# The end of causal linear attention and the token routing of a two-expert layer, rearranged, with 120 products on TensorE whose result nobody reads

## The edit

Four tiles' worth of work moves at the end of the attention. The projections of tiles 7 and 8 go into one bank together, after the loop, and are added to h in one step. The head norm of the last sequence begins in the next to last turn and is interleaved with the other work. The second layernorm of sequences 1 and 2 is computed in one chain, and the normed rows themselves (`x2`) are written by ScalarE instead of VectorE. One part of the weights' low halves (`weights_low(7)`) goes from turn 10 to behind the routing. In the routing, ScalarE clears `xg` instead of GpSimd and writes one half of `colb`; `cole` is computed first and `cola` in three parts, each released as it is ready. TensorE gets 40, 60 and 20 products of 128 x 256 in f16 (`keep_busy`) at three points of the routing; they add into a part of a bank that nothing reads.

```diff
         PT = T - CT
-        rows_at = {CT * b + 8: b for b in range(B - 2)}
+        rows_at = {8: 0}
...
-        low_at = {2: 4, 5: 5, 7: 6, 10: 7}
+        low_at = {2: 4, 5: 5, 7: 6}
...
             pool.wait_ge(s_rank_mm, 1)
-            pool.memset(xg, 0.0).then_inc(s_xg_clear, 1)
             pool.wait_ge(s_xg_clear, 1)
...
-                if 0 <= t - 5 < PT:
+                if 0 <= t - 5 < PT - 2:
                     project(t - 5)
...
-            project(PT - 1)
...
-            def last_project(i):
+            def project_to(place, rows):
                 mm = None
                 for j in range(2):
-                    mm = pe.matmul(bank[4 + i // 2][:, i % 2 * (D + E):(i % 2 + 1) * (D + E)], oT[0:DC + j, i, j, :], wp[0:DC + j, j, :], start=(j == 0), stop=(j == 1))
+                    mm = pe.matmul(place, rows[0:DC + j, j, :], wp[0:DC + j, j, :], start=(j == 0), stop=(j == 1))
                 return mm
 
+            def column(bk, n):
+                return bank[bk][:, n * (D + E):(n + 1) * (D + E)]
+
+            pe.wait_ge(s_atlow_ready, 4 * T)
+            pe.wait_ge(s_t0_free, use0["o", PT - 1] + 1)
+            project_to(column(5, 0), oT[:, (PT - 2) % 2])
+            project_to(column(5, 1), oT[:, (PT - 1) % 2]).then_inc(s_pair_proj, 1)
             pe.wait_ge(s_ohat_ready, B)
-            pe.wait_ge(s_atlow_ready, 4 * T)
             last_outputs_t(0)
             last_outputs_t(1).then_inc(s_last_oT_mm, 1)
             pe.wait_ge(s_last_oT, 1)
-            last_project(0)
-            last_project(1).then_inc(s_last_proj, 1)
+            project_to(column(4, 0), oT[:, 0])
+            project_to(column(4, 1), oT[:, 1]).then_inc(s_last_proj, 1)
             pe.wait_ge(s_ohat_ready, B + 1)
             last_outputs_t(2).then_inc(s_last_oT_mm, 1)
             pe.wait_ge(s_last_oT, 2)
-            last_project(2).then_inc(s_last_proj, 1)
-
-
+            pe.wait_ge(s_t1_free, len(use1))
+            project_to(column(1, 0), oT[:, 2]).then_inc(s_last_proj, 1)
+
+
+            def keep_busy(n):
+
+                for _ in range(n):
+                    pe.matmul(bank[6][:, 256:512], ident16[:], w_half[:, 0, 0, 0:256], start=False, stop=False, skip_group_check=True)
+
+            keep_busy(40)
             pe.wait_ge(s_sel_ready, 1)
             pe.wait_ge(s_ones_ready, 1)
             mv_ = selsum.rearrange("p t e -> p (t e)")
             pe.matmul(bank[0][:, 0:T * E], before[:], mv_, start=True, stop=True)
             pe.matmul(bank[0][:, T * E:2 * T * E], ones[:], mv_, start=True, stop=True).then_inc(s_rank_mm, 1)
 
-            pe.wait_ge(s_onehot_ready, 2)
+            keep_busy(60)
+            pe.wait_ge(s_colb_ready, 2)
             for n in range(2 * T):
+                if n % E == 0:
+                    pe.wait_ge(s_onehot_ready, n // E + 1)
                 mm = pe.matmul(bank[2][:, 0:2 * NSP], cola[:, n, :], colb[:, n, :, :].rearrange("p v j -> p (v j)"), start=(n == 0), stop=(n == 2 * T - 1))
             mm.then_inc(s_src_mm, 1)
 
             pe.wait_ge(s_pb_ready, 1)
             pe.matmul(bank[5][:, 0:T * E], ones[:], pb.rearrange("p t e -> p (t e)"), start=True, stop=True).then_inc(s_imp_mm, 1)
+            keep_busy(20)
 
...
             def rows_high(b):
+                act.wait_ge(s_r2_ready, (1, 2, 2, 3)[b])
+                if b >= 2:
+                    act.wait_ge(s_xlo_ready, 2 * (b - 1))
+                for t in range(b * CT, (b + 1) * CT):
+                    act.activation(x2[:, b % 2, t % CT, :], h[:, t, :], ACT.Identity, bias=nwt[:, 4, t:t + 1], scale=r2[:, t:t + 1]).then_inc(s_x2_ready, 1)
                 act.wait_ge(s_x2_ready, (b + 1) * CT)
                 if b >= 2:
                     act.wait_ge(s_x2_stored[b % 2], 16)
...
-            act.wait_ge(s_t1_full, len(use1))
+            act.wait_ge(s_pair_proj, 1)
             for i, w in ((0, 4 * P), (1, 2 * P)):
                 act.wait_ge(s_last_oT_mm, i + 1)
                 act.activation(oT[0:DC, 2 * i:2 * i + w // (2 * P), :, :].rearrange("p b c n -> p (b c n)"), bank[2 + i][0:DC, 0:w], ACT.Copy).then_inc(s_last_oT, 1)
-            for b in range(B - 2, B):
+            for b in range(1, B):
                 rows_high(b)
             act.wait_ge(s_ls_ready, 1)
             act.activation(ex, ex, ACT.Exp).then_inc(s_ex_ready, 1)
+            act.wait_ge(s_rank_mm, 1)
+            act.activation(xg.rearrange("p k (a n) -> p (k a) n", n=P), ident16[:].unsqueeze(1).broadcast_to([P, 4 * 2 * D // P, P]), ACT.Copy, scale=0.0).then_inc(s_xg_clear, 1)
+            act.wait_ge(s_cole_ready, 1)
+            act.activation(colb[:, :, 0, :], cole, ACT.Copy, scale=row1[:, 0:1]).then_inc(s_colb_ready, 1)
...
-            def second_norm(b):
-
-                t0 = b * CT
-                va, r, nm = nwt[:, 2, 0:CT], r2[:, t0:t0 + CT], nwt[:, 4, 0:CT]
-                n = after(dve.tensor_scalar(va, mv[:, t0:t0 + CT, 1], EPS, None, ALU.add))
-                yield
-                dve.wait_ge(s_step, n)
-                yield from rsqrt_steps(r, va, CT)
-                n = after(dve.scalar_tensor_tensor(out=nm, in0=mv[:, t0:t0 + CT, 0], scalar=-1.0, in1=r, op0=ALU.mult, op1=ALU.mult))
-                yield
-                dve.wait_ge(s_step, n)
-                if b >= 2:
-                    dve.wait_ge(s_xlo_ready, 2 * (b - 1))
-                for cc in range(CT):
-                    dve.tensor_scalar(x2[:, b % 2, cc, :], h[:, t0 + cc, :], r[:, cc:cc + 1], nm[:, cc:cc + 1],
-                                      ALU.mult, ALU.add).then_inc(s_x2_ready, 1)
+            def second_norm(b0, b1):
+
+                ts = slice(b0 * CT, b1 * CT)
+                n_ = (b1 - b0) * CT
+                va, r, nm = nwt[:, 2, 0:n_], r2[:, ts], nwt[:, 4, ts]
+                n = after(dve.tensor_scalar(va, mv[:, ts, 1], EPS, None, ALU.add))
+                yield
+                dve.wait_ge(s_step, n)
+                yield from rsqrt_steps(r, va, n_, sq=nwt[:, 2, T:T + n_])
+                dve.scalar_tensor_tensor(out=nm, in0=mv[:, ts, 0], scalar=-1.0, in1=r, op0=ALU.mult, op1=ALU.mult).then_inc(s_r2_ready, 1)
...
+            def pair_sum():
+
+                ts = slice(PT - 2, PT)
+                dve.wait_ge(s_pair_proj, 1)
+                n = after(dve.tensor_tensor(hr[:, ts, :], bank[5][:, 0:2 * (D + E)].rearrange("p (t d) -> p t d", t=2), hr[:, ts, :], ALU.add))
+                yield
+                dve.wait_ge(s_step, n)
+                for t in range(PT - 2, PT):
+                    n = after(dve.bn_stats(stat[:, t, :], h[:, t, :]))
+                    yield
+                dve.wait_ge(s_step, n)
+                for t in range(PT - 2, PT):
+                    n = after(dve.bn_aggr(mv[:, t, :], stat[:, t, :]))
+                yield
+                dve.wait_ge(s_step, n)
+
+            chain = iter(())
...
-                finish(chain)
                 if t + 1 < T:
                     head_var(t)
+                    if t == T - 2:
+                        chain = head_norm(B - 1, 0, CT - 1)
+                    go_on(chain)
                     if (t + 1) % CT < 2:
                         state_product(t + 1)
+                        go_on(chain)
                     for n in range(2, 4):
                         scores_low(t + 1, n)
+                        go_on(chain)
                 if t >= 5:
-                    finish(tile_sum(t - 5))
+                    together(tile_sum(t - 5), chain)
+                if t != T - 2:
+                    finish(chain)
+                if t == 1:
+                    dve.memset(keep, 1.0)
+                    dve.wait_ge(s_iota_ready, 5)
+                    for k in range(WIN // 2):
+                        n_const = after(dve.memset(pow8[:].rearrange("p (a k) -> p a k", a=2)[:, :, k], float(8 ** k)))
+                    dve.wait_ge(s_step, n_const)
+                    link(dve.memset(keep[:, :, 0:1], 0.0))
...
+            def pair_rows():
+                yield from pair_sum()
+                yield from second_norm(1, B - 1)
 
             head_var(T - 1)
-            chain = head_norm(B - 1, CT - 1, CT)
-            go_on(chain)
-            together(chain, tile_sum(PT - 1))
-            chain = second_norm(B - 2)
-            go_on(chain)
-            go_on(chain)
+            rows = pair_rows()
+            together(head_norm(B - 1, CT - 1, CT), rows)
             width = D + E
             dve.wait_ge(s_last_proj, 1)
-            link(dve.tensor_tensor(hr[:, PT:T - 1, :], bank[4][:, 0:2 * width].rearrange("p (t d) -> p t d", t=2), hr[:, PT:T - 1, :], ALU.add))
+            n_last = after(dve.tensor_tensor(hr[:, PT:T - 1, :], bank[4][:, 0:2 * width].rearrange("p (t d) -> p t d", t=2), hr[:, PT:T - 1, :], ALU.add))
+            go_on(rows)
+            dve.wait_ge(s_step, n_last)
             for t in range(PT, T - 1):
-                go_on(chain)
                 dve.bn_stats(stat[:, t, :], h[:, t, :])
-            finish(chain)
```

(77 more changed lines are left out.)

12 lines of the change are left out of this document (5 added, 7 removed).

## What the kernel has to compute

```python
h = concat([image_attention(x), txt])             # (4, 384, 192): 4 sequences of 3 tiles of 128 tokens
# causal linear attention with 12 heads, on layernorm(h)
kv_states = cumsum(einsum('blhd,blhde->blhde', k_f, v_f) * (1 + gate), axis=1)
out_num = einsum('blhd,blhde->blhe', q_f, kv_states)
out = layernorm_per_head(out_num / den)           # "o" in the kernel
h = h + out @ Wproj + bproj
# the expert layer, on flat = layernorm(h): 1536 tokens, 8 experts, the best 2 of each token
logits = flat @ router_w.T
probs = softmax(logits); topk_probs, topk_idx = top_k(probs, 2)
balance = 1.01 + 0.1 * (probs.sum(axis=0) - 1)    # one number for each expert
w = topk_probs / balance[topk_idx]; w = w / w.sum(-1)
outs = silu(flat @ w1[e].T) @ w2[e].T             # for the two experts e of each token
h = h + (outs * w).sum(over the two)
```

## Baseline

| | before |
|---|---|
| time, median of 3 runs | 347.89 us (347.06 to 350.15) |
| the profiled execution's own time | 346.29 us |
| its span | 344.5 us |
| TensorE busy | 236.7 us (69%) |
| VectorE busy | 227.3 us (66%) |
| ScalarE busy | 168.6 us (49%) |
| GpSimd busy | 117.3 us (34%) |

### Its profile

The page is one execution under the profiler, slowest core; times in us unless marked ns, Lnnn a source line. Parts: engine busy times, 40 slices in busy tenths (PEclk is TensorE's granted clock), DMA queues, the critical chain, the costliest instruction groups (busy, mean ns, idle before and its releaser), DMA issues.

```text
span 344.5 us, 7083 instructions
## 1 busy us (share of the span) xinstructions
PE 236.7 (69%) x2261; PEld 162.1 (47%) x2262; DVE 227.3 (66%) x686; ACT 168.6 (49%) x396; POOL 117.3 (34%) x152
## 2 busy tenths in 40 slices
PE   4868983876764976987957111598889698789600
PEld 3254573453442654765645111266666466467400
DVE  1285586899986476799898998254545545356565
ACT  1355053387789888896820120065444545346201
POOL 4000014145440431212310130745676566646401
PEclk9999986599997699898585555589999999999955
DMA  6990005000000001300001110111121111100076
GB/s 201 295 205 0 3 0 183 1 1 3 0 3 0 2 18 77 94 3 2 10 29 34 34 34 1 57 45 52 43 66 44 41 51 46 44 23 29 18 215 197
DMA packets 13389, 18.99 MB, mean 55 GB/s; under 512 B 3451, under 2 KB 11138, under 8 KB 12850
## 3 DMA queue, kind: packets, MB, share of 16 engines
q1 hardware_dynamic: 10018, 13.90, 13.3%
q0 software_dynamic: 3024, 4.73, 4.4%
q10 hardware_dynamic: 320, 0.01, 0.1%
HBM read 14.69 MB, written 5.41 MB: 58 GB/s over the span
## 4 chain that ended last, share of the span: by engine, by line
PE 33%; DVE 31%; ACT 10%; issue 9%; DMA 6%; another core or an unknown queue 4%; SPq 4%; POOL 1%; DVEq 0%; ACTq 0%; POOLq 0%
PE bank L965 4%; DVE at_half L1444 3%; DMA qk<-in_w1b 3%; PE bank L651 2%; DVE third_place L1394 2%; PE bank L950 2%; DMA v<-y_rows 2%; PE bank L978 2%; DVE wx L1288 2%; PE bank L980 2%; PE bank L979 2%; SPq L424 1%; PE bank L954 1%; PE bank L953 1%
## 5 line engine op out<-in xcount | busy, mean ns | idle before, releaser
L1207 ACT ACTIVATE qk<-bank 128x512 f32<-128x512 f32 x31 | 18.5, 597 | 63.6 <-PE bank L954 44.4
L565 POOL DMA_INDIRECT y_rows<-qk,dst_row x31 | 32.0, 1033 | 33.9 <-DVE qk L1741 17.7
L560 POOL DMA_INDIRECT qk<-x_rows,tok_row x32 | 33.8, 1058 | 24.2 <-DVE tok_row L1702 12.3
L978 PE MATMUL bank<-wx,qk 128*128 x124 | 30.6, 246 | 0.7 <-DVE qk L1735 0.5
L980 PE MATMUL bank<-wx,qk 128*128 x124 | 30.5, 246 | 0.5 <-issue 0.5
L979 PE MATMUL bank<-wx,qk 128*128 x124 | 30.5, 246 | 0.2 <-issue 0.2
L1444 DVE SCALAR_TENSOR_TENSOR at_half<-bank,at_half 128x384 f16<-128x384 f32 x48 | 24.7, 550 | 7.4 <-ACT at_half L1131 7.3
L1729 DVE TENSOR_TENSOR qk<-qk 128x512 f16<-128x512 f32 x31 | 21.7, 701 | 10.0 <-ACT qk L1208 8.6
L1735 DVE COPY qk<-bank 128x512 f16<-128x512 f16 x31 | 13.1, 421 | 22.2 <-PE bank L965 10.3
L1741 DVE TENSOR_SCALAR qk<-bank 128x192 f32<-128x192 f32 x31 | 10.9, 353 | 19.6 <-remote 16.8
L965 PEld LDWEIGHTS bank<-ident,qk 128*128 128x128 f16 x248 | 15.9, 99 | 14.1 <-DVE qk L1729 6.6
(11 more groups left out here) (318 smaller groups left out, 693.3 us busy)
## 6 DMA issues: line engine op xcount, KB each, us to landing
early<-in_w SPq DMA_DIRECT2D x4, 768.0 KB, 4.4
qk<-in_w1a SPq DMA_DIRECT2D x2, 1024.0 KB, 5.6
qk<-in_w1b SPq DMA_DIRECT2D x4, 512.0 KB, 10.3
x_rows<-xr SPq DMA_DIRECT2D x4, 288.0 KB, 2.3
v<-y_rows SPq DMA_DIRECT2D x4, 288.0 KB, 5.1
qk<-y_rows SPq DMA_DIRECT2D x4, 288.0 KB, 5.4
out<-hr SPq DMA_DIRECT2D x4, 288.0 KB, 3.1
at_half<-in_wq SPq DMA_DIRECT2D x1, 704.0 KB
```

The lines of the kernel that those rows point to most:

```text
L560: pool.indirect_dma_start(xg[:, i % 4, :], None, x2_dram, bass.IndirectOffsetOnAxis(ap=tok_row[:, i:i + 1], axis=0), bounds_check=NTOK - 1 ...
L565: pool.indirect_dma_start(y_dram, bass.IndirectOffsetOnAxis(ap=dst_row[:, i:i + 1], axis=0), ye[:, i % 4, :], None, bounds_check=2 * NTOK ...
L978: pe.matmul(o_, actT[:, k, 0, c], w[:, W2H + d:W2H + d + D], start=(m == 0), stop=False)
```

## On the chip

New time over old: 0.967, so faster.

| | before | changed |
|---|---|---|
| time, median of 10 runs | 345.9 us (342.34 to 350.15) | 335.4 us (331.36 to 339.92) |
| ratio to before (95% interval) | 1 | 0.967 (0.9617 to 0.9723) |
| the profiled execution | 346.29 us, span 344.5 us | 338.94 us, span 337.2 us |
| VectorE busy | 227.3 us | 216.2 us |
| head variance of turn 2 to the last projection's sum | 65.7 us | 58.3 us |

A forecast was written before the change was run, and what follows sets the result against it. From 171 to 220 us one serial chain, mostly on VectorE, was taken to bound the kernel, with TensorE mostly waiting. The terms 5.5 + 1.5 + 1.8 + 0.3 + 2.2 - 1.3 gave 10.0 us, so 337.9 us, range 332.5 to 343.

The forecast's parts named there:

- The attention's end: Attention's end: low weights, row writes and norm chain leave VectorE's path, last head norm starts earlier; last sum about 5.5 us sooner.
- The cast of 1.68 us on 8 elements: Routing: the cast lies on GpSimd's clearing of 1.37 us; with the clearing on ScalarE it should shrink by 1.5 us.
- The one-hot matrices: Routing: splitting the 3.36 us comparison so products run beside it, and moving 0.6 us to ScalarE, gives about 1.8 us.
- Row writes removed between selection and ranks: Routing: VectorE's row writes no longer stand between selection and ranks, which gives 0.3 us.
- The fillers' clock: Start of expert tiles: fillers have the clock up, ten wide products come 0.22 instead of 0.43 us apart; 2.2 us back.
- 1.3 us lost behind the first 40: Routing: 40 fillers take 8.5 us at low clock, selection about 5; 1.3 us charged for waiting rank products, if clock rises.
- The sum: Whole kernel: 5.5 + 1.5 + 1.8 + 0.3 + 2.2 - 1.3 = 10.0 us gained, so 337.9 us.

## Afterwards

### Why the prediction was right

**The main cause.** The change makes the kernel faster because the serial line through VectorE, ScalarE and TensorE at the end of the attention got 7.4 us shorter (65.7 to 58.3 us from the head variance of turn 2 to the last projection's sum), and the routing behind it 2.7 us (20.0 to 17.3 us). That is 10.1 us of the 10.5 us between the medians, 345.9 and 335.4 us. With the routing as before and no fillers, the attention's part alone kept its 58.3 us, and the kernel took 336.78 us, ratio 0.972 (0.957 to 0.987) to the kernel before on that chip. The 120 fillers bring no share of the gain that the whole times show: without them the changed kernel took 331.31 us (ratio 0.966 (0.957 to 0.976), where the changed kernel has 0.967), and added alone to the kernel before they gave 1.009 (1.003 to 1.014). In the routing's 2.7 us they do have 0.8 us: without them it is 18.1 us.

**What the 7.4 us are made of.** The kernel before with only its 12 row writes moved from VectorE to ScalarE had 1.6 us less in this stretch (ratio 0.992), and with one low-weights step of 1.8 us moved behind the routing as well another 1.6 us (ratio 0.984). Beginning the last head norm a turn earlier gave about 1.0 us, and deferring the norm chain of sequence 1, 2.6 us of VectorE's time, gave nothing: even where it was, it ran under TensorE's projections (with it put back: the same 58.3 us, and the routing 0.4 us shorter). The remaining 3.1 us are not taken apart by a run of their own: two projections that go into one bank without a wait for VectorE between them, a last sum that no longer stands behind the norm chain of sequence 2, constants written earlier, and the order inside the turns. Runs with the same code differ by up to 0.9 us in this stretch, with the clock, all of it ahead of the head variance of turn 10; from there on they repeat within 0.03 us, and there the gain is 4.5 us (20.10 to 15.65 us).

**The attention's end, put at 5.5 us.** The mechanism was right and the size too small: 7.4 us. One premise was wrong: TensorE was said to mostly wait from 171 to 220 us, with its clock at half. In the attention's end it was busy for 8.65 of the 12 us from 180 to 192, at the half clock, and from 172 to 178 us the clock was at full. That fits what the run with the norm chain put back shows: the chain runs under TensorE's projections. In absolute time the last sum came 8.6 us sooner, of which 1.2 us lie ahead of turn 2, where the traces differ by up to 5 us anyway.

**The cast of 1.68 us on 8 elements in the routing, said to shrink by 1.5 us because GpSimd's clearing of `xg` lies beside it.** The cast did shrink, to 0.16 us, but not for the clearing alone. With the clearing back on GpSimd and the new order of the one-hot matrices undone, the cast took 0.16 us as well, and the stretch from the last projection's sum to the row list was 19.6 us, against 18.1 us in the changed kernel without fillers; 1.3 us of this lies in the one-hot matrices, and 0.2 us is left for the clearing. What an overlap costs depends on which VectorE instruction falls beside it. Moving only the row writes took the same cast to 0.17 us. What moving the clearing alone would have given in the old order, no run shows.

**The one-hot matrices, put at 1.8 us.** They gave 1.3 us (7.59 to 6.25 us from the slot numbers to the row list).

**Row writes removed between selection and ranks, put at 0.3 us won.** Alone they gave just that: with only the row writes moved, it was 6.46 instead of 6.74 us from the last sum to VectorE's copy of the rank products. What the sum left out is what GpSimd does when its rows come sooner. In the changed kernel it makes the low halves of sequences 1 and 2 during the selection, and VectorE's small instructions are held there (0.93 us for one that took 0.26): from the last sum to the rank products it is 6.21 us instead of 5.25, and to their copy 6.93 instead of 6.74.

**The fillers' clock, put at 2.2 us won for the first wide products, and 1.3 us lost behind the first 40.** Both sizes failed. The first 40 took 6.19 us and ended before the selection did: no loss in this trace, and 0.3 us in another kernel's, where the clock came up later and they took 6.98 us. They even won 0.5 us that the sum did not have, since the rank products ran at the full clock. The last 20 were the ones in the way. The one-hot products ahead of them had kept TensorE busy for 1.24 of 4 us, and then it had 0.55 us of work in 4; the granted clock was 0.50, the 20 took 4.47 us, and the first wide product came 7.11 us after the gather was issued, where without fillers it was 5.66. The products then did run at 0.22 instead of 0.42 us and gave 1.26 us back. From the gather's issue to the first result it is 13.9 us before and after. The Trainium skill, in its page "TensorE: Matmul & The Clock Gate", Part 1, says that the default state is throttled and activity releases the throttle; the traces agree, with 0.50 after the idle stretch and 0.98 behind the last fillers, and they add what the release cost here.

**The sum.** Predicted was a sum of 10.0 us and 337.9 us; measured are 10.5 us between the medians and 335.4 us. Of the 2.5 us between the times, 2.0 come from the base: the sum was taken off 347.89 us, the median of three runs, where ten runs gave 345.9. By the stretches it is 7.4 for the attention's end, less 1.0 for the slower selection, 2.3 from the rank products to the slot numbers (7.14 to 4.81 us), 1.3 for the one-hot matrices, and 0 for the fillers in front of the experts: 10.0 us again, but not term by term. The 2.3 are, but for rounding, 0.3 for the row writes, 0.5 for the rank products at the full clock, and 1.6 for what GpSimd falls beside: the cast 1.5 less, the shift of the tile counts ahead of it 0.7 less (0.88 to 0.17 us), the product behind it 0.6 more. The attention gave 1.9 us more, and the clock's gain, which did not come, had been put at 2.2. Errors of both signs met, and that the total came out to the tenth is luck.

### What to carry to other kernels

When a stage is one serial line over several engines, look for what each engine does in it that nobody waits for, and move that off the line; then ask what runs beside the line afterwards. Handing one bank back and forth between two engines is worth removing even where each wait is short. Fill an idle TensorE to raise its clock only if the fillers end before the work arrives and if matrix products are what that stage waits for. Here the 40 in front of the rank products came near that and won 0.5 us, the last 20 did not, and leaving all out costs nothing that the whole times show.

### What the runs showed of the hardware that was not expected

- Half the TensorE clock cost nothing in some turns and showed in others. In the kernel before, with the clock at 0.50 and TensorE busy for 7.83 of 8 us, turn 8 to turn 9 took 6.26 us; with the row writes moved, the clock was at full, TensorE was busy for 5.70 of 8 us, and it took the same 6.26 us. But from turn 7 to turn 10 the changed kernel's order took 15.4 to 15.5 us in four traces in which the clock was at half for part of 154 to 158 us, and 14.6 us in the one in which it stayed at full.
- A GpSimd instruction beside VectorE does not slow VectorE evenly. It holds single small instructions: a cast of 8 elements took 1.68 us instead of 0.16, a subtraction of 96 elements 0.93 instead of 0.26, while the reductions of 96 elements beside the same GpSimd work took 0.25 us as always. In the kernel before, the cast began 0.3 us ahead of the clearing, beside GpSimd's low halves, and ended with the clearing (203.4 and 203.3 us). The same clearing of 1.4 us cost 0.2 us where a cast met only its last 0.4 us; a product with two inputs fully beside it took its usual 0.36 us, and one of the same shape beside GpSimd's subtractions, which read their operands, 0.97 us. The Trainium skill, in its page "GPSIMD Engine Reference", section "1. Specifications", says that GpSimd's SBUF interfaces are shared with VectorE, with contention for VectorE instructions in a 2-port mode or with two SBUF inputs; the held ones seen here were casts, scalar operations and two-input operations, which fits it.
- The fillers' clock did not last: behind 4 us in which TensorE was busy for 1.24 us it had fallen to 0.50 again, just before the stage for which it would have been wanted.
